# Two one-hot chunks of different tables by one VectorE instruction, and a PSUM copy of the high parts

## The edit

Table h (of the eight with 8 chunks) is now looked up in two phases of four chunks: the phase p handles the second half of table p - 1 and the first half of table p, chunk by chunk in turns, and one VectorE instruction writes the one-hot chunks of both tables (125 x 2 x 512) for the same row number. The first four chunks of table 0 and the last four of table 7 stay single; the two tables of 10 chunks are paired with each other through a last phase. That makes 38 instructions for pairs and 8 for single chunks in place of 84. The ring still holds four chunks, so two pairs. The products add up in four PSUM banks in place of two. For tables 1 to 7 ScalarE writes the high part a second time, into PSUM banks that the tiles use later, and VectorE's subtraction reads it there. Two memsets of PSUM are gone, the ids of a table are asked for at another count, and a constant of the gathers' schedule goes from 1.3 to 1.15.

```diff
--- before.py
+++ after.py
@@ -60,6 +60,12 @@
 WN = 2 * NF
 SG = 32
 BS = 8
+NPAIR = NH - 2
+PHASES = NPAIR + 2
+HK = CHUNKS[0] // 2
 NB_DOT = SG // BS
 
 
@@ -78,6 +84,7 @@
 
 NHALF = 2
 NB = 4
+NBANK = 4
 
 PLACE = [h % NB for h in range(NH)] + [3]
 BEFORE = [max([g for g in range(h) if PLACE[g] == PLACE[h]], default=-1) for h in range(NT)]
@@ -89,9 +96,44 @@
 
 
 
-FIRST_CHUNK, HALF_STEPS, TILE_STEPS, FIRST_TILE, BANK_STEPS, GATHER_STEPS = 1.3, 5, 23, 12, 2, 3
+FIRST_CHUNK, HALF_STEPS, TILE_STEPS, FIRST_TILE, BANK_STEPS, GATHER_STEPS = 1.15, 5, 23, 12, 2, 3
 FIRST_LOOKUP, FIRST_GATHER, LANDING, LEAD = 15, 9, 5, 24
+assert CHUNKS[:NPAIR] == [2 * HK] * NPAIR and CHUNKS[NPAIR] == CHUNKS[NPAIR + 1] and HK % NO == 0 and NI == NO == 4
 assert ST == 4 and LAG1 < LAG2 < ST and NCH % NO == 0 and NH % 2 == 0 and NX == 10 and NGX == BACK + 1 == NG - 1
+def phase_tables(p):
+    if p in (0, NPAIR):
+        return [min(p, NPAIR - 1)]
+    return sorted([p - 1, p] if p < NPAIR else [NPAIR, NPAIR + 1], key=lambda h: h % NI)
+def phase_chunks(p):
+    if p > NPAIR:
+        return range(CHUNKS[NPAIR])
+    return range(HK * (p % 2), HK * (p % 2) + HK)
+def chunks_before(p):
+    return sum(len(phase_tables(q)) * len(phase_chunks(q)) for q in range(p))
+def first_phase(h):
+    return h if h < NPAIR else NPAIR + 1
+def last_phase(h):
+    return h + 1 if h < NPAIR else NPAIR + 1
+def chunks_through(h):
+    p = last_phase(h)
+    tables = phase_tables(p)
+    return chunks_before(p + 1) - (len(tables) - 1 - tables.index(h))
 
 
 
@@ -156,7 +198,7 @@
         table_hi = sb("table_hi", [CR, FROM[NT], P], f32r)
         table_lo = sb("table_lo", [CR, FROM[NT], P], f32r)
         rows = [sb(f"rows{i}", [P, NC, P]) for i in range(NR)]
-        hot_ids = [sb(f"hot_ids{i}", [P, ST * P], i32) for i in range(NI)]
+        hot_ids = sb("hot_ids", [P, NI, ST * P], i32)
         half_ids = sb("half_ids", [P, ST * P], i32)
         onehot = sb("onehot", [CR, NO, ST * P], f32r)
         row_number = sb("row_number", [P, len(KINDS), CH])
@@ -181,10 +223,14 @@
         scratch = [nc.dram_tensor(f"dots_scratch{i}", (SR, P), fp32, kind="Internal").ap() for i in range(2)]
 
         ps_hot = [ps(f"ps_hot{i}", [P, ST * P]) for i in range(2)]
-        ps_tr = [ps(f"ps_tr{i}", [P, TG, P]) for i in range(2)]
+        ps_tr_pair = ps("ps_tr_pair", [P, 2, TG, P])
+        ps_h_pair = ps("ps_h_pair", [P, 2, 4, P])
+        apart = [pair.rearrange("p a c d -> p (a c) d")[0:CR] for pair in (ps_tr_pair, ps_h_pair)]
+        ps_tr = [ps_tr_pair[:, i] for i in range(2)]
         ps_dot = [ps(f"ps_dot{i}", [P, ST * P]) for i in range(2)]
-        ps_h1 = ps("ps_h1", [P, M1, P])
-        ps_h2 = ps("ps_h2", [P, 4, P])
+        ps_h1 = ps_h_pair[:, 0]
+        ps_h2 = ps_h_pair[:, 1]
 
 
         last_h1 = [ps_hot[0][:, 0:P], ps_hot[1][:, 0:P], ps_tr[0][:, 0, :], ps_tr[1][:, 0, :]]
@@ -214,7 +260,7 @@
         half_onehot_ready = sem("half_onehot_ready")
         half_onehot_used = sem("half_onehot_used")
         half_read = sem("half_read")
-        hot_read = [sem(f"hot_read{i}") for i in range(2)]
+        hot_read = [sem(f"hot_read{i}") for i in range(NBANK)]
         rows_ready = [[sem(f"rows_ready{t}_{part}") for part in range(2)] for t in range(ST)]
         transposed = [sem(f"transposed{t}") for t in range(ST)]
         tr_read = [sem(f"tr_read{i}") for i in range(2)]
@@ -289,8 +335,16 @@
         def banks_through(n, t, pair):
             return ST // 2 * groups_before(n) + (groups(n) * (t + 1) + 1 - pair) // 2
 
         def hot_uses(n, h):
-            return (NH // 2) * n + h // 2
+            return len(range(h % NBANK, NH, NBANK)) * n + h // NBANK
+        def hot_uses_through(n, k):
+            return len(range(k, NH, NBANK)) * (n + 1)
+        def half_bank(c):
+            return banks[2] if c == 0 else banks[0]
 
         def ids_uses(n, h):
             return len(range(h % NI, NH, NI)) * n + h // NI
@@ -309,6 +363,10 @@
 
         def splits(h, part=1):
             return part + 1 if h == 0 else h + 2
+        def has_apart(h):
+            return 0 < h < NPAIR
 
         def in_table(table, h, part):
             a, b = part_of(h, part)
@@ -359,7 +417,7 @@
 
             def load_hot_ids(n, h):
                 ids = x["hot_ids"][h:h + 1, bass.ds(n * (ST * P), ST * P)].rearrange("a s -> (a s)")
-                sp.dma_start(hot_ids[h % NI][:, :], ids.partition_broadcast(P))\
+                sp.dma_start(hot_ids[:, h % NI, :], ids.partition_broadcast(P))\
                   .then_inc(hot_ids_ready[h % NI], 16)
 
             def load_half_ids(n):
@@ -387,7 +445,7 @@
                     if first:
                         sp.wait_ge(lo_ready, splits(BEFORE[h]))
                         load_table(sp, h)
-                    wait(onehot_ready, NCH * n + FROM[h - NI + 1])
+                    wait(onehot_ready, NCH * n + chunks_before(last_phase(h - NI) + 1))
                     load_hot_ids(n, h)
                 if first:
                     sp.wait_ge(lo_ready, splits(BEFORE[NH]))
@@ -478,7 +536,8 @@
             def split_low(h, part=0):
                 a, b = part_of(h, part)
                 dve.wait_ge(hi_ready, splits(h, part))
-                dve.tensor_tensor(in_table(table_lo, h, part), staging[h][:, a:b], in_table(table_hi, h, part),
+                high = apart[h % 2] if has_apart(h) else in_table(table_hi, h, part)
+                dve.tensor_tensor(in_table(table_lo, h, part), staging[h][:, a:b], high,
                                   ALU.subtract).then_inc(lo_ready, 1)
 
 
@@ -501,19 +560,24 @@
             def supertile(n, first=False, final=False):
                 if not first:
                     dve.wait_ge(half_onehot_used, halves(min(n, NHALF), 0))
-                for h in range(NH):
-                    if first:
-                        split_low(h)
-                    dve.wait_ge(hot_ids_ready[h % NI], 16 * (ids_uses(n, h) + 1))
-                    for c in chunks(h):
-                        if first and h == 0 and c == part_of(0, 1)[0]:
-                            split_low(0, 1)
+                for p in range(PHASES):
+                    tables = phase_tables(p)
+                    for h in tables:
+                        if first_phase(h) == p:
+                            if first and p == 1:
+                                split_low(0, 1)
+                            if first:
+                                split_low(h)
+                            dve.wait_ge(hot_ids_ready[h % NI], 16 * (ids_uses(n, h) + 1))
+                    a, d = tables[0] % NI, tables[-1] % NI - tables[0] % NI
+                    for k in phase_chunks(p):
+                        c = chunks_before(p) + len(tables) * (k - phase_chunks(p)[0])
                         if not (first and c < NO):
-                            dve.wait_ge(onehot_used, NCH * n + c - NO + 1)
-                        k = c - FROM[h]
-                        row = row_number[0:CR, KINDS.index(CHUNKS[h]), k:k + 1]
-                        dve.tensor_scalar(onehot[:, c % NO, :], hot_ids[h % NI][0:CR, :], row, None,
-                                          ALU.is_equal).then_inc(onehot_ready, 1)
+                            dve.wait_ge(onehot_used, NCH * n + c + len(tables) - NO)
+                        row = row_number[0:CR, KINDS.index(CHUNKS[tables[0]]), k:k + 1]
+                        dve.tensor_scalar(onehot[:, c % NO:c % NO + len(tables), :],
+                                          hot_ids[0:CR, a:a + d + 1:d or 1, :], row, None, ALU.is_equal)\
+                           .then_inc(onehot_ready, len(tables))
                 if first:
                     split_low(NH)
                 if not gathered(n):
@@ -543,9 +607,6 @@
 
             for i in range(2):
                 dve.memset(zT[i][96:P, 1, :], 1.0).then_inc(cleared, 1)
-            for i in range(2):
-                dve.memset(ps_dot[i][:, :], 0.0).then_inc(cleared, 1)
             dve.wait_ge(row_number_ready, 2)
             supertile(0, first=True)
             for n in range(1, NS - 1):
@@ -561,14 +622,19 @@
             def split_high(h, part=0):
                 a, b = part_of(h, part)
                 act.wait_ge(raw_ready[h] if h else first_ready[part], 32)
-                act.copy(in_table(table_hi, h, part), staging[h][:, a:b]).then_inc(hi_ready, 1)
+                high = act.copy(in_table(table_hi, h, part), staging[h][:, a:b])
+                if has_apart(h):
+                    if h > 2:
+                        act.wait_ge(lo_ready, splits(h - 2))
+                    high = act.copy(apart[h % 2].bitcast(f32r), staging[h])
+                high.then_inc(hi_ready, 1)
 
             def half_out(n, c):
                 act.wait_ge(half_onehot_used, halves(n, c) + NX)
                 if c:
                     act.wait_ge(dot_done, NB_DOT * (tile(n, 1) + 1))
                 at = column0(2 * c) + NC - 1
```

(53 more changed lines are left out.)

## The computation

```python
e = jnp.stack([tbl_0[ids[:, 0]], tbl_1[ids[:, 1]], ..., tbl_26[ids[:, 26]]], axis=1)   # 2048 x 27 x 128
dot = jnp.einsum('bnd,bmd->bnm', e, e)                     # 27 x 27 for each sample
z = dot.reshape(2048, 27 * 27)[:, [i * 27 + j for j in range(1, 27) for i in range(j)]]  # 351 pairs
h = jnp.concatenate([z, dense_ctx], axis=1)                # 367
h = jnp.maximum(h @ W_top1 + b_top1, 0.0)                  # 512
h = jnp.maximum(h @ W_top2 + b_top2, 0.0)                  # 256
y = h @ W_top3
```

## Baseline

| | before |
|---|---|
| median of 3 runs | 507.25 us (504.3 to 508.26) |
| the profiled execution's own time | 507.95 us |
| span of that execution | 506.1 us |
| mean granted TensorE clock | 0.879 |
| TensorE matmul busy | 393.3 us (78%) |
| VectorE busy | 215.7 us (43%) |
| ScalarE busy | 97.7 us (19%) |
| GpSimd busy | 272.8 us (54%) |

### Its profile

How to read it: one execution, slowest core, us unless ns; L and a number is a source line. 1 busy time by engine, 2 the same in 40 slices (tenths; PEclk the granted TensorE clock), 3 DMA queues, 4 the chain that set the end, 5 groups by cost and what they waited for, 6 DMA issues and landing times.

```text
span 506.1 us, 9230 instructions
## 1 busy us (share of the span) xinstructions
PE 393.3 (78%) x3768; PEld 334.4 (66%) x3768; DVE 215.7 (43%) x462; ACT 97.7 (19%) x190; POOL 272.8 (54%) x272
## 2 busy tenths in 40 slices
PE   4886855649289996966959994898808899787996
PEld 2665644539267776856958784788707678677985
DVE  4997921311058981311229981111204798111210
ACT  2333111112011112111211111222101121212222
POOL 6887874526547775424347674343563767545100
PEclk9999985959699998878889997787956999977999
DMA  8999151523427311224226511043421641132231
GB/s 210 237 225 192 51 153 31 127 57 73 98 47 168 89 48 48 53 58 105 51 68 136 138 49 41 22 97 88 95 70 28 145 117 52 38 67 62 58 58 22
DMA packets 71138, 45.24 MB, mean 89 GB/s; under 512 B 53100, under 2 KB 59628, under 8 KB 71096
## 3 DMA queue, kind: packets, MB, share of 16 engines
q1 hardware_dynamic: 60578, 25.80, 23.7%
q0 software_dynamic: 8448, 17.32, 12.9%
q10 hardware_dynamic: 2070, 1.53, 1.3%
HBM read 38.75 MB, written 5.87 MB: 88 GB/s over the span
## 4 chain that ended last, share of the span: by engine, by line
PE 59%; issue 15%; DVE 10%; another core or an unknown queue 8%; DMA 5%; ACT 2%; ACTq 0%; SPq 0%; DVEq 0%
PE ps_hot L701 10%; PE ps_hot L703 9%; PE ps_hot L747 9%; DVE onehot L515 8%; PE ps_h L760 8%; PE ps_dot L747 7%; PE ps_tr L729 7%; PE ps_h L782 5%; DMA dots<-in_tbl 4%; PE ps_h L803 2%; DVE table_lo L481 1%; DMA dots_scratch<-dots 1%; PE ps_hot L718 1%; DMA zT<-dots_scratch 1%
## 5 line engine op out<-in xcount | busy, mean ns | idle before, releaser
L471 POOL DMA_INDIRECT rows<-in_tbl,cold_ids x264 | 271.9, 1030 | 202.8 <-issue 71.2
L515 DVE TENSOR_SCALAR onehot<-hot_ids,row_number 125x512 fp32r<-125x512 int32 x336 | 147.0, 493 | 13.5 <-PE ps_hot L703 8.5
L701 PE MATMUL ps_hot<-onehot,table_hi 125*128 125x512 f32 x336 | 136.6, 407 | 19.3 <-DVE onehot L515 11.9
L703 PE MATMUL ps_hot<-onehot,table_lo 125*128 125x512 f32 x336 | 133.9, 399 | 0.0
L701 PEld LDWEIGHTS ps_hot<-onehot,table_hi 125*128 125x128 f32 x336 | 64.8, 193 | 42.7 <-issue 21.4
L747 PE MATMUL ps_hot<-eT 128*54 128x54 f32 x1024 | 48.2, 245 | 52.0 <-issue 51.5
L747 PEld LDWEIGHTS ps_hot<-eT 128*54 128x54 f32 x1024 | 41.7, 158 | 59.0 <-issue 56.8
L703 PEld LDWEIGHTS ps_hot<-onehot,table_lo 125*128 125x128 f32 x336 | 65.0, 193 | 12.4
L531 DVE COPY eT<-ps_tr 128x512 f32<-128x512 f32 (+1 forms) x36 | 23.3, 648 | 110.4 <-PE ps_tr L729 52.2
L729 PE MATMUL ps_tr<-ident,rows 128*128 128x128 f32 x264 | 48.2, 313 | 20.7 <-ACT eT L611 12.2
L760 PE MATMUL ps_h<-zT,w 128*128 128x128 f32 x360 | 56.0, 301 | 0.0
(11 more groups left out here) (39 smaller groups left out, 138.2 us busy)
## 6 DMA issues: line engine op xcount, KB each, us to landing
hot_ids<-in_hot_ids SPq DMA_DIRECT2D x40, 256.0 KB
dots_scratch<-dots SPq DMA_DIRECT2D x62, 87.8 KB
rows<-in_tbl,cold_ids POOLq DMA_INDIRECT x264
zT<-dots_scratch SPq DMA_DIRECT2D x47, 58.5 KB
w<-in_tbl SPq DMA_DIRECT2D x3, 448.0 KB
dots<-in_tbl SPq DMA_DIRECT2D x2, 560.0 KB
dots<-in_tbl SPq DMA_DIRECT2D x2, 448.0 KB
w<-in_tbl SPq DMA_DIRECT2D x1, 560.0 KB
```

The costliest lines, as they stand in the source:

```text
L471: pool.indirect_dma_start(out=rows[k % NR][:, f, :], out_offset=None, in_=x["cold"][f][:, :], in_offset=bass.IndirectOffsetOnAxis(ap=cold_ ...
L515: dve.tensor_scalar(onehot[:, c % NO, :], hot_ids[h % NI][0:CR, :], row, None, ALU.is_equal).then_inc(onehot_ready, 1)
L701: pe.matmul(ps_hot[h % 2][:, :], table_hi[:, c, :], onehot[:, c % NO, :], start=(c == FROM[h]), stop=False)
L703: pe.matmul(ps_hot[h % 2][:, :], table_lo[:, c, :], onehot[:, c % NO, :], start=False, stop=(c == FROM[h + 1] - 1)).then_inc(onehot_used, 1)
```

## Measured

Change in run time: +2.0%.

The changed kernel took 517.2 us (median of 10 runs, 514.01 to 521.31) against 507.53 us for the kernel before in as many runs: a ratio of 1.0202, with a 95% interval of 1.0153 to 1.0251. It is slower. The comparison leaves disturbed executions out, so a ratio can differ by some tenths of a per cent from the quotient of the medians beside it. Repeated on another chip, the changed kernel stood at 1.0161 (1.0058 to 1.0264) and 1.0113 (1.0058 to 1.0168).

The account below looks back on a forecast made before the run. The prediction took VectorE to bound the first supertile's lookups and TensorE the later ones; gains of 4.5 us and 1.5 us made 6 us off 507.25, forecast as 501.5 us, range 493 to 510.

Parts of the forecast that it names:

- The sum, 6 us off 507.25: Whole kernel: 4.5 us saved in the first supertile's lookups and 1.5 us in the others.
- 84 chunks of two matmuls make 38 us whatever VectorE does: Third supertile's lookups: TensorE, at 0.227 us per matmul, sets the time; later supertiles gain only 0 to 1 us each.
- 4 to 5 us of gain in the first supertile: First supertile's lookups: VectorE is the limit, so 4 to 5 of its 7.8 us saved should come off.
- The way to slower: One-hot ring: VectorE refills two pairs late, TensorE loses 0.1 us at each of 152 pairs; 518 us, slower by over 1% 0.18.
- The price of a pair: VectorE in the lookups: a one-hot pair of 1024 columns takes about 750 ns where two singles take 956.
- The saving that was summed from it: VectorE in the lookups: the 38 pairs of a supertile save about 7.8 us.
- The high parts read from PSUM: VectorE's subtraction of the low parts: reading the high part from PSUM gains 0 to 1 us.
- ScalarE's seven second copies are hidden: First supertile's lookups: the second ScalarE copies cost nothing, as ScalarE is busy only about a third of this stage.

## Afterwards

### Why the prediction was wrong

It foretold 501.5 us (493 to 510), faster; the kernel took 517.2 us. (The sum, 6 us off 507.25, gives 501.25 us; the 0.25 us decide nothing.)

- **Main cause.** The kernel is slower because the one-hot chunks are written and handed over in pairs while the ring kept its four slots. With a single instruction for each chunk, handed over by itself, and all else of the change kept, the ratio to the kernel before fell on one chip from 1.0113 (1.0058 to 1.0168) to 0.9940 (0.9900 to 0.9980). With single instructions that still wait for pairs the loss was larger, 1.0433 (1.0327 to 1.0538) against 1.0161 (1.0058 to 1.0264) for the changed kernel on the same chip. The trace shows how the lookups stretch: renewing a pair's slots takes 1.31 us, the products of the other pair cover 1.15 us, and TensorE is late before nearly every second pair, mostly by 0.16 to 0.4 us. The lookups of the four supertiles grow from 174.0 to 196.9 us. Pairs are not all of that stretch: with single chunks in the same series as the changed kernel they took 188.4 us against its 198.0, so 9.6 us go with the pairs and 14.4 us stay with the rest of the change, which together did not make that kernel slower than before.
- **The step that failed** was "84 chunks of two matmuls make 38 us whatever VectorE does", and with it 4 to 5 us of gain in the first supertile. The matmul pitch was right (0.23 us), but it is the floor only while a written chunk is always at hand, and the sum never asked how long a slot takes to come back. The third supertile's lookups took 45.3 us, and the first supertile's ended at 67.2 us in place of 61.0, a loss of 6.2 us where a gain was summed. That the rest of the change (the new order of the chunks, the later ids, the four banks) takes nothing from the lookups was a second miss: with single chunks and all of it kept, the third supertile's lookups still took 43.0 us in place of 39.0, and the first's ended at 63.8 us.
- **The way to slower** that the prediction named, two pairs in the ring with 0.1 us lost at each of 152 pairs and 518 us, was the one that happened. The stretch was mis-sized, 0.17 us per pair in the third supertile in place of 0.1 (with the part of the new order in it), and most of it came back: of 22.9 us lost in the lookups, 18.3 us are missing from the rest of the span, in a wait of 5.75 us in place of 11.60 and in a last stretch at a granted clock of 0.98 in place of 0.91 that took 73.8 us in place of 77.5. The share of each in the 18.3 us is not separated. That 518 lies so near to 517.2 is luck, since the sum behind it has neither the size of the loss nor what came back. I gave slower by over 1% a chance of only 0.18, with no estimate of the turn of a slot that could have borne it out.
- **The price of a pair** of chunks written by one instruction, 750 ns, was right: 753. The saving that was summed from it, 7.8 us of VectorE in each supertile, was too large, because singles that follow each other without a pause overlap: 16 of them took 7.20 us before, 0.45 us each and not 0.478. The one-hot writes of `hot_ids` went from 147.0 to 130.3 us, 4.2 us for each supertile. Even that shortened nothing, since VectorE then idled for the slots.
- **The high parts read from PSUM**, counted as 0 to 1 us of gain, saved nothing in the subtraction: 1.21 us with either source. The Trainium skill, "VectorE: DVE Perf Modes", section on the perf-mode tier table, has `tensor_tensor` on fp32 in the basic mode from SBUF and from PSUM alike; the trace agrees (1214 ns from PSUM, 1216 from SBUF). That ScalarE's seven second copies are hidden, as the prediction had it, is not refuted: without them the ratio was 1.0073 (1.0033 to 1.0113) against 1.0113 (1.0058 to 1.0168), so a small cost of theirs remains possible.
- **A rival that was not named** is GpSimd's. The median gather in the third supertile's lookups takes 1054 ns before, 1160 after, and 1422 with room for three pairs of slots. The Trainium skill, "SBUF — State Buffer", section "Who interferes with whom", says that a `tensor_scalar` in a two-port mode and GpSimd use one shared pair of ports, and that the later one is blocked. The gathers of this case agree in direction: 0.94 us while VectorE is quiet, and, in the kernel before with six slots, 4.00 us through eight writes without a pause. It is not the main cause here, since the kernel with the quickest gathers (1.00 us; single instructions that wait for pairs) was the slowest of those that hand over pairs; but with three pairs of slots, where the lookups were back at 39.8 us, the ratio to the kernel before was only 0.9998 (0.9937 to 1.006), and on that chip, where the changed kernel was not timed, the kernel without the second copy, with stretched lookups, stood at 1.0004 (0.9942 to 1.0066). So repairing the stall with a third pair brought nothing that can be told from noise.
- **Open.** How much of that repair's missing gain went to the slower gathers, to the two waits for ids (2.08 and 0.92 us) and to the clock; and so how much of the lost time runs through the stall of TensorE, and how much through what the pairs do to the rest of the span. The new order, the four banks and the new constant of the gathers' schedule (1.15 for 1.3) were not tried alone; with single chunks all of them together stood at 0.9940.

### What to carry to other kernels

When an instruction is made to produce two buffers at once, count the ring in units of what is handed over: four slots in pairs are a double buffer. Before summing what the engine saves, add up one turn of a slot from rows (consumer's last instruction to its end, the wake-up, the write, the wake-up back) and compare it with what the consumer has left in the meantime; here it was 1.31 us against 1.15 us. And where VectorE feeds TensorE while GpSimd issues gathers, look at the gathers before filling VectorE's pauses: a third pair of slots brought the third supertile's lookups from 45.3 to 39.8 us, but the median gather there went from 1160 to 1422 ns, and no gain in time was seen.

### What was not expected of the hardware

- More slots made the kernel before slower, by 3.8% (2.7 to 4.9): in the one trace, of an execution of 562.15 us, VectorE ran ahead, 16 gathers were issued between 6 and 54 us in place of 32, and their median went from 1166 to 2810 ns. There, deeper buffering of one engine went with a slower issue on another.
- In the same trace a gather's instruction lasted across many VectorE instructions, not one: 4.00 us over eight writes of 3.25 us together.
- In the stretch behind the last lookups the granted clock was 0.98 for the changed kernel, which had stalled in the lookups, and 0.91 for the kernel before, which had not, 73.8 against 77.5 us for the same products. It repeats: in the four further traces of kernels that write pairs into four slots (two of the changed kernel, two of it without the second copy of the high parts) the clock was 0.93 to 0.95 and the stretch 74.4 to 75.7 us. With three pairs of slots it was 0.91 and 79.7 us, with single chunks 0.91 and 77.7 or 78.4 us. The single instructions that were handed over in pairs had stalled too and still got 0.91, with 76.8 us, so stalls alone do not decide the clock; what does is not shown.
